# Storing the output inside the last feed-forward stage instead of in a stage of its own

**Profile.** One profiled execution on the slowest core, in us unless ns is written; L12 is line 12 of the kernel. 1 busy time (PEld: TensorE's weight loads), 2 busy tenths in 40 slices (PEclk: granted clock), 3 DMA queues, 4 the chain that ended last, 5 costly groups with the idle time before them and its releaser, 6 DMA issues. The chain is left out here.

```text
span 2136.5 us, 45550 instructions
## 1 busy us (share of the span) xinstructions
PE 1979.9 (93%) x16998; PEld 1089.5 (51%) x16998; DVE 1791.1 (84%) x2383; ACT 1366.1 (64%) x3435; POOL 1235.1 (58%) x599
## 2 busy tenths in 40 slices
PE   6586899999999999799999999968999999999997
PEld 2233555655555555345544444334555555555553
DVE  6986799999999997468888888447999999999993
ACT  8455566667666666336676767745666667666663
POOL 0216878887777776434122222257778877877760
PEclk9799999999999999999999999979999999999999
DMA  2003211211111111142321222022111211211111
GB/s 65 0 1 103 59 38 36 46 41 33 44 41 36 36 43 24 61 133 66 92 52 51 52 52 52 15 83 72 43 36 36 48 39 36 46 37 35 41 31 45
DMA packets 85473, 101.38 MB, mean 47 GB/s; under 512 B 13504, under 2 KB 60552, under 8 KB 83208
## 3 DMA queue, kind: packets, MB, share of 16 engines
q1 hardware_dynamic: 82824, 96.77, 18.0%
q10 hardware_dynamic: 2432, 1.70, 0.3%
HBM read 33.94 MB, written 10.49 MB: 21 GB/s over the span
## 5 line engine op out<-in xcount | busy, mean ns | idle before, releaser
L853 POOL TENSOR_TENSOR ffn_RN<-ffn_SS,ffn_mhalf 128x16 f32<-128x16 f32 x128 | 372.5, 2910 | 266.5 <-DVE ffn_SS L799 266.0
L847 POOL TENSOR_TENSOR ffn_QK<-ffn_T 128x1024 f32<-128x1024 f32 x128 | 421.5, 3293 | 18.9 <-DVE ffn_T L747 18.7
L594 ACT ACTIVATE ffn_PB<-ffn_s,ffn_NM 128x128 f32<-128x128 f32 x1024 | 360.2, 385 | 102.9 <-DVE ffn_NM L769 102.5
L2001 DVE TENSOR_REDUCE attn_b_NX<-attn_b_s 128x1 f32<-128x512 f32 (+3 forms) x608 | 364.4, 656 | 60.0 <-PE attn_b_s L1702 57.7
L1919 ACT ACTIVATE attn_b_PT<-attn_b_s 128x1024 f32<-128x1024 f32 (+1 forms) x320 | 284.0, 939 | 122.3 <-PE attn_b_s L1736 121.9
L638 ACT ACTIVATE ffn_SQ<-ffn_w 128x1024 f32<-128x1024 f32 x128 | 131.1, 1024 | 305.3 <-DVE ffn_T L747 305.0
L841 POOL TENSOR_TENSOR ffn_PB<-ffn_PB,ffn_RDEN 128x1024 f32<-128x1024 f32 x128 | 243.6, 1903 | 26.9 <-DVE ffn_RDEN L732 26.9
L379 PE MATMUL ffn_w<-ffn_Wqkv,ffn_H 128*128 128x512 f32 x512 | 245.4, 602 | 10.1 <-ACT ffn_SQ L638 5.6
L763 DVE TENSOR_TENSOR ffn_QK<-ffn_QK,ffn_RN 128x1024 f32<-128x1024 f32 x128 | 246.7, 1928 | 1.4 <-POOL ffn_RN L853 0.3
L594 ACT ACTIVATION_READ_ACCUMULATOR ffn_PB<-ffn_s,ffn_NM 128x1 f32 x1024 | 230.6, 225 | 0.0
L1702 PE MATMUL attn_b_s<-attn_b_KS,attn_b_QS 62*128 62x512 f32 (+3 forms) x768 | 222.4, 402 | 0.7 <-DVE attn_b_NX L2001 0.5
(11 more groups left out here) (250 smaller groups left out, 3771.5 us busy)
## 6 DMA issues: line engine op xcount, KB each, us to landing
ffn_Voff<-ffn_Vcur SPq DMA_DIRECT2D x248, 128.0 KB, 2.3
ffn_H<-ffn_Y SPq DMA_DIRECT2D x64, 128.0 KB, 2.5
ffn_H<-ffn_U SPq DMA_DIRECT2D x64, 128.0 KB, 2.5
attn_b_QS<-attn_b_qk_parts SPq DMA_DIRECT2D x64, 128.0 KB
attn_b_KS<-attn_b_qk_parts SPq DMA_DIRECT2D x64, 128.0 KB
attn_b_qk_parts<-attn_b_RP SPq DMA_DIRECT2D x6, 1024.0 KB, 8.3
ffn_rope<-in_ffn_rope_dram SPq DMA_DIRECT2D x4, 1024.0 KB, 7.9
attn_b_rope<-attn_b_OS SPq DMA_DIRECT2D x252, 16.0 KB
```

Of the source, the lines that this page charges most:

```text
L594: last = act.activation(PB[:, x % 2, e, p, :], s_ps[:, e, p * P:(p + 1) * P], ACT.Exp, bias=NM[:, x % 2, e, p:p + 1], accum_out=DEN[:, x % ...
L847: pool.tensor_tensor(QK[:, x % 2, :, :, :].rearrange("p c q k -> p (c q k)"), T1[:, :, :, :].rearrange("p c h k -> p (c h k)"), T2[:, :, : ...
L853: pool.tensor_tensor(RN[:, x % 2, :], SS[:, x % 2, :], mhalf[:, :], ALU.pow).then_inc(rnorm, 1)
L2001: dve.tensor_reduce(at, bank, AX_X, ALU.max, negate=True).then_inc(s1_read, 1)
```

**Old kernel.**

| | before |
|---|---|
| median of 3 runs | 2143.59 us (2139.92 to 2143.76) |
| span of the profiled execution | 2136.5 us |
| mean granted TensorE clock | 0.975 |
| busy PE / DVE / ACT / POOL | 93% / 84% / 64% / 58% |

**Reference program.**

```python
def _layer(x, wqkv, qs, ksc, wo, lg, lb, w1, b1, w2, b2):
    ...
    o = local_attention(q, k, v)
    o = o.transpose(0, 2, 1, 3).reshape(b, n, INNER)
    x = x + o @ wo
    h = shift_token(x)
    mu = h.mean(-1, keepdims=True)
    var = h.var(-1, keepdims=True)
    h = (h - mu) / jnp.sqrt(var + 1e-05) * lg + lb
    h = h @ w1 + b1
    a, g = jnp.split(h, 2, axis=-1)
    h = a * jax.nn.gelu(g, approximate=False)
    x = x + h @ w2 + b2
    return x
...
x = L0_attn_a_x
x = x + _L0_attn_a_ref(_layernorm(x, axis=-1), ...)
x = x + _L0_ffn_ref(_layernorm(x, axis=-1), ...)
x = x + _L0_attn_b_ref(_layernorm(x, axis=-1), ...)
x = x + _L0_ffn_ref(_layernorm(x, axis=-1), ...)
return x          # (4, 1024, 128)
```

**Modification.** The output stage is gone. The last feed-forward stage gets a buffer `O` and turns a finished tile of X (four transposes into bank 1 of `m_ps`) some steps after it was finished; ScalarE copies it to `O`, and the queue stores it in one transfer of 256 KB. This is done for tiles 0 to 4 of the second layer in the pipeline and for tiles 5 and 6 in the drain. The last tile is made with tokens on partitions: VectorE adds the attention residual U and the bias to X ahead of time; TensorE puts X, turned by a product with the identity, into the halves of the two banks of `m_ps`, and adds AG times W2 to it, with AG as the stationary operand in pieces of 128 tokens. Each bank holds two sequences, and its accumulation is begun (`start`) by the first of them alone. VectorE copies the first bank and ScalarE the second, with a store of 128 KB behind each.

```diff
--- before.py
+++ after.py
@@ -148,7 +148,7 @@
     return lambda c: buffer[:, c // 2, pad + c % 2 * 512:pad + (c % 2 + 1) * 512]
 
 
-def ffn_stage(nc, d, keep, stage):
+def ffn_stage(nc, d, keep, stage, out=None):
 
 
 
@@ -190,6 +190,7 @@
         H2, SQ2, RS, HN = (sb(name, [P, NB * P]) for name in ("H2", "SQ2", "RS", "HN"))
         G = sb("G", [HC, NHC, NB * P])
         AG = sb("AG", [HC, NHC, NB * P])
+        O = sb("O", [P, 2, NB, P]) if out is not None else None
         w0_ps, w1_ps, s_ps, m_ps = (ps(n, [P, 2, 512]) for n in ("w0", "w1", "s", "m"))
         nsq, nrs = [SQ2, H2], [RS, HN]
 
@@ -210,6 +211,8 @@
             sem(n) for n in ("gate_mm", "value_mm", "wo_mm", "centre_mm", "mean_mm", "w2_mm"))
         gelu, hid, u, u_edge, sq2, lnvar, rstd, hn, ynext, x_added = (
             sem(n) for n in ("gelu", "hid", "u", "u_edge", "sq2", "lnvar", "rstd", "hn", "ynext", "x_added"))
+        x_turned, o_first, o_copied, o_last = (sem(n) for n in ("x_turned", "o_first", "o_copied", "o_last"))
+        s_stored = [sem(f"stored{i}") for i in range(2)]
         EARLY = 3
 
 
@@ -231,11 +234,19 @@
             k = i % NB
             g = i // NB
             ahead = {"gate2": (0, 2), "value2": (0, 2), "value1": (1, 2), "value0": (1, 2), "wo": (1, 1),
-                     "centre": (2, 1), "mean": (2, 1), "w2": (3, 2), "gate01": (3, 1)}
+                     "centre": (2, 1), "mean": (2, 1), "w2": (3, 2), "gate01": (3, 1), "out": (2, 3)}
             at, lag = ahead[phase]
             if phase == "w2" and g - lag == LAST - 1:
                 at = 2
             return g - lag if k == at and 0 <= g - lag < DEPTH * NT else None
+
+        def out_at(i):
+            if out is None:
+                return None
+            g = mlp_at(i, "out")
+            if i - TILES + 1 - NB in (0, 1):
+                return LAST - 2 + i - TILES + 1 - NB
+            return g if g is not None and DEPTH * NT - NT <= g < LAST - 2 else None
 
         def mlp_bank(g, half, j):
             if g == LAST:
@@ -308,6 +319,10 @@
                 sp.dma_start(Voff[0:WIN, b, :], Vcur[0:WIN, g % 2, b, :]).then_inc(s_voff[b], 16)
                 if g >= 1:
                     sp.dma_start(Voff[WIN:P, b, :], Vcur[WIN:P, (g - 1) % 2, b, :]).then_inc(s_voff[b], 16)
+
+            def store(g, first, last):
+                sp.dma_start(out[first:last, g % NT * P:(g % NT + 1) * P, :].rearrange("b p c -> p b c"),
+                             O[:, g % 2, first:last, :]).then_inc(s_stored[g % 2], 16)
 
             shifted_input(0)
             shifted_input(1)
@@ -323,11 +338,21 @@
                     window_values(i + 2)
                     if (i + 2) % NB == NB - 1 and (i + 2) // NB + 2 < DEPTH * NT:
                         shifted_input((i + 2) // NB + 2)
+                if out_at(i) is not None:
+                    sp.wait_ge(o_copied, out_at(i) - NT + 1)
+                    store(out_at(i), 0, NB)
                 if i == 1:
                     sp.dma_start(W2[:, :, :, :], d["w2"].rearrange("a k j n -> k a j n")).then_inc(s_w2, 16)
                     sp.dma_start(rope[:, 1, :, :, :, :], d["rope"].rearrange("k p t c e -> p k t c e"))\
                       .then_inc(s_rope1, 16)
                     sp.dma_start(Wqkv[:, 1, :, :], d["wqkv"][1].rearrange("k (c n) -> k c n", c=3)).then_inc(s_qkv1, 16)
+            if out is not None:
+                sp.wait_ge(o_first, 1)
+                store(LAST, 0, NB // 2)
+                sp.wait_ge(o_last, 1)
+                store(LAST, NB // 2, NB)
+                sp.wait_ge(s_stored[0], 16 * NT // 2)
+                sp.wait_ge(s_stored[1], 16 * (NT // 2 + 1))
 
         @block.tensor
         def _(pe):
@@ -453,6 +478,36 @@
             def hidden(g, half, j):
                 pe.matmul(mlp_bank(g, half, j), W1[:, g // NT, half, j, :], HN[:, :], start=True, stop=True)\
                   .then_inc(gate_mm if half else value_mm, 1)
+
+            def turn_out(g):
+                pe.wait_ge(x_added, g - NT + 1)
+                pe.wait_ge(hid, 3 * min(g + 2, LAST))
+                if g >= LAST - 2:
+                    pe.wait_ge(lnvar, LAST + 1)
+                    pe.wait_ge(o_copied, g - NT)
+                for b in range(NB):
+                    at = b * T + g % NT * P
+                    last = pe.transpose(m_ps[:, 1, b * P:(b + 1) * P], X[:, at:at + P], ident[:, :])
+                last.then_inc(x_turned, 1)
+
+            def last_bank(b):
+                return m_ps[:, b // 2, b % 2 * P:(b % 2 + 1) * P]
+
+            def last_output():
+                pe.wait_ge(x_added, NT)
+                pe.wait_ge(hn, LAST + 1)
+                pe.wait_ge(o_copied, NT - 1)
+                for b in range(NB):
+                    at = b * T + (NT - 1) * P
+                    pe.matmul(last_bank(b), X[:, at:at + P], ident[:, :], start=(b % 2 == 0), stop=False,
+                              skip_group_check=True)
+                pe.wait_ge(hid, 3 * LAST + 3)
+                for b in range(NB):
+                    for j in range(NHC):
+                        last = pe.matmul(last_bank(b), AG[:, j, b * P:(b + 1) * P], W2[:, DEPTH - 1, j, :],
+                                         start=False, stop=(j == NHC - 1), skip_group_check=True)
+                    if b % 2:
+                        last.then_inc(w2_mm, 1)
 
             norm_centre(0)
             norm_centre(1)
@@ -481,6 +536,8 @@
                 if g is not None and g < LAST:
                     pe.wait_ge(hid, 3 * g + 1)
                     hidden(g, 0, 0)
+                if out_at(i) is not None:
+                    turn_out(out_at(i))
                 if real(i - 2) and not values_first(i):
                     attend(i - 2)
                 if real(i):
@@ -490,7 +547,9 @@
                 if norm_at(i) is not None:
                     norm_mean(norm_at(i))
                 g = mlp_at(i, "w2")
-                if g is not None:
+                if g == LAST and out is not None:
+                    last_output()
+                elif g is not None:
                     pe.wait_ge(hid, 3 * g + 3)
                     if g + 1 < LAST:
                         pe.wait_ge(lnvar, g + 2)
@@ -558,6 +617,8 @@
                         pe.wait_ge(n_ln, NT)
                     if g == LAST:
                         pe.wait_ge(ynext, g)
+                    if out_at(i) is not None:
+                        pe.wait_ge(o_copied, out_at(i) - NT + 1)
                     pe.matmul(m_ps[:, 1, :], keep["mean"][:, :], SQ2[:, :], start=True, stop=True).then_inc(mean_mm, 1)
 
         @block.scalar
@@ -603,6 +664,13 @@
                     act.wait_ge(wo_mm, g - 1)
                 act.activation(OT[:, g % 2, :, b, :], w1_ps[:, 1, :].rearrange("p (q c) -> p q c", c=P), ACT.Copy)\
                    .then_inc(ot, 1)
+
+            def copy_out(g):
+                act.wait_ge(x_turned, g - NT + 1)
+                if g >= NT + 2:
+                    act.wait_ge(s_stored[g % 2], 16 * ((g - NT) // 2))
+                act.activation(O[:, g % 2, :, :], m_ps[:, 1, :].rearrange("p (b c) -> p b c", b=NB), ACT.Copy)\
+                   .then_inc(o_copied, 1)
 
             norm_square(0)
             norm_square(1)
@@ -647,6 +715,8 @@
                     if x >= 2 * NB:
                         act.wait_ge(o, x - 2 * NB + 1)
                     act.activation(Vcur[:, x // NB % 2, x % NB, :], w1_ps[:, 0, :], ACT.Copy).then_inc(v_read, 1)
+                if out_at(i) is not None:
+                    copy_out(out_at(i))
                 if real(i - 2) and not values_first(i):
                     attended(i - 2)
                 g = mlp_at(i, "centre")
@@ -671,6 +741,11 @@
                     norm_rstd(norm_at(i))
                 if i == -1:
                     fold_gain()
+            if out is not None:
+                act.wait_ge(w2_mm, LAST + 2)
+                act.wait_ge(s_stored[LAST % 2], 16 * (NT // 2 - 1))
+                act.activation(O[:, LAST % 2, NB // 2:NB, :],
+                               m_ps[:, 1, 0:NB // 2 * P].rearrange("p (b c) -> p b c", c=P), ACT.Copy).then_inc(o_last, 1)
 
         @block.vector
         def _(dve):
@@ -718,6 +793,11 @@
                     else:
                         dve.wait_ge(u, g + 1)
                         dve.tensor_copy(U[:, (g + 1) % 2, :, 0:1], U[:, g % 2, :, P:1 + P]).then_inc(u_edge, 1)
+                    if g == LAST and out is not None:
+                        xs = X[:, :].rearrange("p (b t) -> p b t", b=NB)[:, :, t * P:(t + 1) * P]
+                        dve.wait_ge(u, g + 1)
+                        dve.scalar_tensor_tensor(out=xs, in0=U[:, g % 2, :, 1:1 + P], scalar=COLS[:, DEPTH - 1, 2:3],
+                                                 in1=xs, op0=ALU.add, op1=ALU.add).then_inc(x_added, 1)
                 g = mlp_at(i - 1, "value2")
                 if g is not None:
                     hide(g, 2)
@@ -769,6 +849,12 @@
```

(47 more changed lines are left out.)

**After the run.** New time over old: 0.9966, so close to no change.

| | before | after |
|---|---|---|
| median | 2143.52 us (10 runs, 2139.35 to 2149.64) | 2135.64 us (10 runs, 2131.40 to 2139.64) |
| ratio after / before | | 0.9966, 95% interval 0.9954 to 0.9978 |
| profiled execution: own time, span | not recorded, 2136.5 us | 2133.41 us, 2131.7 us |

What follows compares the result with a forecast made beforehand. VectorE was taken to bound the steady part, one chain from hidden products to stores the drain. Drain ending at 2130.9 instead of 2136.5, plus 0.5 steady, less 0.5 clock: 5.6 us less, 2138.0 us, range 2134.5 to 2142.5.

Steps and rivals of the forecast that it cites:

- five tiles turned in steps 46 to 62: Steady part of the last feed-forward stage: TensorE waits 2.1 us for a transfer, ScalarE has room; 0.5 us added.
- VectorE's early sum ahead of the last hidden value of tile 14: Drain: the sum over X delays what follows by about 0.75 us, moving the hidden products' end to 2119.7.
- clock kept up at the last hidden products: Drain: transposes of tile 13 in the pause before them could return up to 1.5 us; 0.5 counted.
- from the last hidden product to the end: Drain: from hidden products ending at 2119.7, through turning, copying, products and storing, to the span's end at 2130.9.
- The turned tile 14: Drain, after the hidden products: four transposes on TensorE, 0.7 us.
- The eight passes that put X of the last tile into its bank: Drain, after ScalarE's copy of tile 14: four f32 products, 1.3 us, to 2122.4.
- the 24 passes of AG times W2: Drain, last tile: twelve 128-column products at 0.13 to 0.17 a pass, 3.1 to 4.0 us, to 2126.0.
- The wait for ScalarE's copy of tile 14: Drain: the copy takes 0.7 us, and only then does its bank take X of the last tile.
- the store: End of the drain: after a half copy of 0.5 us, the same 4.4 us of storing as before.
- a pause of 2.1 us on TensorE in step 62: Steady part: TensorE's wait for a transfer, read in a step of that place, behind the 0.5 us added.
- The forecast's own worst case: Seven turned tiles each delay TensorE's transposed probabilities about 1 us, 36 small products run at half pace: 2148 us; slower 0.06.
- rival as the main cause: Transposes in TensorE's pauses keep the clock up: last tile's stretch shortens 3 us or more, time at least 3 us lower; no chance given.

Runs made afterwards that it cites:

- the sixth profile with the transposes: The changed kernel with VectorE's early sum over X moved behind the last hidden product of tile 14; 2134.67 us against 2144.29, ratio 0.9944 (0.9922 to 0.9966).

**Why the prediction was right, and which of its terms were off.**

The forecast was 5.6 us less; the timed runs give 7.3 less (4.7 to 9.9). Direction, size and place of the gain held, and some terms did not. The table adds up the kernel from step 45 of the last feed-forward stage to the end (232.5 us before, 224.7 after). Of the two profiles of each kernel it takes the one in which the lower clock fell on neither step 62 nor the W2 product of tile 14. The hidden products are the six products of a tile with W1, twelve passes; tiles 14 and 15 are the last two:

| term | forecast | measured |
|---|---|---|
| five tiles turned in steps 46 to 62 (four cost 0.5 each, the one in step 62 nothing) | +0.5 | +2.0 |
| VectorE's early sum ahead of the last hidden value of tile 14 | +0.75 | +0.8 |
| clock kept up at the last hidden products | -0.5 | -1.7 |
| from the last hidden product to the end | 17.5 to 11.2, -6.3 | 17.5 to 8.6, -8.9 |
| sum | -5.6 | -7.8 |

That the sum came so close is partly luck: the cost in the steady steps was taken 1.5 us too small, and the gains by the clock and at the end 1.2 and 2.6 us too small, so the errors cancel in part.

**The main cause.** The gain comes from taking seven of the eight tiles off the end. Before, when the last tile of X was complete, a new stage began 1.4 us later, turned 32 blocks in eight groups, each with a copy behind it, and stored eight pieces; from the last update of X to the end it took 12.3 us. With the seven tiles turned and stored in the pipeline and the last tile made as before, that part took 4.7 us (X complete at 2124.0, end at 2128.7), and the timed ratio was 0.9961 (0.9946 to 0.9975), against 0.9966 (0.9954 to 0.9978) for the whole change. By the rows, 5.4 of these 7.6 us are the turning and copying behind the last update (6.5 us for eight groups, 1.1 for the last tile alone), 1.3 the change of stage, and 0.8 a shorter tail of the last store; no run separates the three. The new layout of the last tile is worth 0.9 us net by the rows: 1.6 us less at the end (8.61 against 10.25), and 0.8 us more ahead of it for the early sum. The timed runs can't tell that much apart.

**The end was over-priced.** The forecast had the parts of the end right and took most of them too long: 11.2 us from the last hidden product to the end of the span, where 8.6 were measured. The turned tile 14 kept TensorE for 0.45 us beyond the hidden products, not 0.7. The eight passes that put X of the last tile into its bank took 1.0, not 1.3, and the 24 passes of AG times W2 2.84, not 3.1 to 4.0. The wait for ScalarE's copy of tile 14 cost what was said: 0.8 us, 0.6 of it the copy, against 0.7. The largest miss is the store: 3.2 us from the last copy to the end instead of 4.4. The 4.4 us was the tail of eight transfers of 256 KB, which landed 2.4 to 3.6 us after issue; the last half tile is 128 KB behind one other, and both halves landed in 1.8. In the four profiles with the eight large stores this tail is 4.4 to 5.4 us, in the four with two halves at the end 3.1 to 3.6. Whether the size or the number of transfers ahead shortens it, no run separates.

**The steady part was under-priced; this step was wrong.** The forecast read a pause of 2.1 us on TensorE in step 62 and took it for the slack of all the places where tiles are turned. In step 62, the last but one of the attention steps, no projection is left ahead of the awaited transfer. In steps 46, 50, 54 and 58 TensorE goes from the V projection to the scores without a pause, and VectorE already waited 0.40 us for the turned probabilities. Each group of four transposes, 0.60 us on TensorE, became 0.5 us of the kernel: 16 steps with four such groups take 168.5 us, and 166.5 without them (166.6 with transposes in the drain alone). The forecast's own worst case named this path. It counted about 1 us for each of seven tiles, and it is 0.5 for each of four: two others lie in pauses of TensorE, and those of tile 14 are part of the 8.6 us at the end.

**The clock.** TensorE is granted one of two levels, 1.0 (2.4 GHz) or 0.5 (1.2 GHz) of full speed. The forecast counted 0.5 us for a clock kept up by the transposes of tile 13, which stand in the pause before the last hidden products. Without them these products ran partly at the lower level each time, twelve passes in 7.1 us: in both profiles of the kernel before, and in all eight profiles at the same place of the first feed-forward stage, which has no such transposes in any kernel. With them they ran at the upper level in five profiles of six (5.4 us), and in the sixth took 8.5. So the transposes give back 1.7 us most of the time, three times what was counted. The transposes in the steady steps have no part in it: with those of the drain alone the twelve passes took 5.4 us too. The clock is no rival as the main cause. It accounts for 1.7 of the 7.8 us. The kernel before with all the transposes and nothing else had 1.7 us less in the drain and 2.0 more in the steady steps, and measured 0.9990 (0.9973 to 1.0007) of its time.

Elsewhere the lower clock moves between executions of one program. The W2 product of tile 14 took 4.54 us in one profile of the changed kernel and 2.84 in the other; step 62 of the kernel before was slow in one and fast in the other, and the same step of the first feed-forward stage was fast in all eight profiles. The Trainium skill, TensorE: Matmul & The Clock Gate, Part 1, says that the gate judges recent activity in a window that runs free of the kernel, so that the place of a transition varies from run to run. The rows just named agree with that.

**What stays open.** Why the clock fell in the sixth profile with the transposes, after the same instructions and gaps as in another where it stayed up, is not shown. How often that happens can't be told from six profiles. Nor was it tried to leave the four tiles of the steady steps to the drain. By these rows that might save up to 2.0 us, less whatever the drain can't hide.

**What to carry to other kernels.**

A last stage that only rearranges and stores is best dissolved into the drain of the stage before it: what is gained is the serial part behind the last result, here 12.3 us down to 4.7. Price the inserted work in the very step where it goes, by the wait of the limiting engine on the engine that gets it: a pause read in a step without projections says nothing of a steady one. And compare two profiles from a row ahead of the change, since here the identical stages before it differed by 2.9 us.

**What the runs showed of the hardware.**

- One program's profiles differ by the place of the granted clock's fall: the same six passes took 2.84 or 4.54 us, with the same instructions and gaps ahead of them.
- Four transposes (0.63 us) in a pause of TensorE went with the upper clock for the twelve passes behind it in five profiles of six (5.4 us); without them the same passes took 7.1 us in ten places of ten.
- With AG as the stationary operand, 24 passes of 128 columns, each with a weight load of its own, took 2.84 us, the same as six passes of 512 columns with six loads: the 24 loads ran in 2.76 us alongside the passes.
- Of eight stores of 256 KB issued behind each other, the median landed 2.6 to 3.5 us after issue in four profiles; the two of 128 KB at the end landed in 1.8 to 1.9.
